# Turning and dividing attention heads two groups at a time, and reordering the start of the feed-forward passes

## Chip, cores and metric

One core of one Trainium2 chip runs the whole kernel. The metric is the device time of one execution in microseconds, as the median of several runs.

## The reference

```
x = x + 0.5 * ffn(layernorm(x))      # 8 sequences of 256 tokens, 256 features
x = x + attention(layernorm(x))      # 16 heads of 16, keys and values in 4 groups, causal
x = x + 0.5 * ffn(layernorm(x))

ffn:  route = sigmoid(x @ router_w); each token goes to its best of 8 experts
      out = (silu(x @ gate_w[e]) * (x @ up_w[e])) @ down_w[e] * max(route)
attention: softmax(q k^T / 4, causal) v, per head; output heads side by side
```

## The kernel before

Tokens are sorted by expert into tiles of up to 128; a feed-forward pass runs at least 17 tiles, each gathered, normalised on VectorE, turned on TensorE, copied by ScalarE, multiplied with gate, up and down weights, and scattered. The routing of the last three sequences and the slots of the further tiles are worked out on VectorE beside the first tiles. Attention runs a loop of 32 steps, one per sequence and group of four heads: scores for the next step, maxima for later steps, exponentials on ScalarE, masks on GpSimd, then the product with the values. That product has features on the partitions; ScalarE copies it to `OT`, TensorE turns it back to tokens on the partitions in the next step, and VectorE divides by the sum of the exponentials and adds to `xt` one step later. The semaphore `a_x3` counts the added groups, and the next turn waits for it, since both use one bank. The last steps of the loop also carry the routing of the second feed-forward pass.

Of the kernel before, what the change touches and what calls it, by code (L numbers as in the profile page):

```python
# [24 lines left out]
P = 128  # L25
# [35 lines left out]
WARM_FRONT = 7  # L61
WARM_WAIT = 12
PHASE_TILES = ((0, TA), (TA, NT))
NV = 11
XG, OB, QB, VB = NE, 4, 3, 4
FIRST_B = (5, 6)
FIRST = 5
# [3 lines left out]
LOGIT_ROUNDS = ((0, 4), (4, 5), (5, 8))  # L71
SIDE = (0, 2)
FINAL = B - 1
NQV = 4
QW = 64
NQB = S // QW
LATE = NH // 4 * B - 7


# [3 lines left out]

CONSTB = {"identb": P, "before": P, "ones": P, "iota": P, "toks": NT * 2, "mask": HG * P}
CONSTB_AT = dict(zip(CONSTB, np.cumsum([0] + list(CONSTB.values())[:-1]).tolist()))
# [39 lines left out]
def constants():  # L125

    p = np.arange(P)
    f = np.zeros((P, CONST_N), np.float32)
    b = np.zeros((P, CONSTB_N), np.float32)

    def put(a, at, name, v):
        v = np.asarray(v, np.float32).reshape(-1, np.asarray(v).shape[-1])
        a[:, at[name]:at[name] + v.shape[1]] = v

    put(f, CONST_AT, "ident", np.eye(P))
    put(f, CONST_AT, "desc", NE - np.arange(NE)[None])
    put(f, CONST_AT, "lower", (np.arange(NE)[None, :] < np.arange(NE)[:, None]).reshape(1, -1))
    put(f, CONST_AT, "srow", np.arange(NSB)[None])
    put(f, CONST_AT, "base", P * np.arange(NE)[None])
    put(f, CONST_AT, "end", P * (np.arange(NE)[None] + 1))  # L140
    put(f, CONST_AT, "over", P * (NE - 1 - np.arange(NE)[None]))

    put(f, CONST_AT, "prow", p[:, None])
    col = np.arange(2 * P // 4)
    put(f, CONST_AT, "pick", (p[:, None] % P // 32 % TB == col[None] // NE % TB) &
        (p[:, None] % 32 // NE == col[None] // (TB * NE)) & (p[:, None] % NE == col[None] % NE))
    toks = np.zeros((P, NT, 2))
    toks[:, :, 0] = P * np.arange(NT)[None] - PAD
    toks[:, :, 1] = p[:, None]
    put(b, CONSTB_AT, "toks", toks.reshape(P, -1))  # L150
    put(b, CONSTB_AT, "identb", np.eye(P))
    put(b, CONSTB_AT, "before", p[:, None] < p[None, :])
    put(b, CONSTB_AT, "ones", np.ones((1, P)))
    put(b, CONSTB_AT, "iota", p[None, :])
    half = np.arange(QW)
    put(b, CONSTB_AT, "mask", np.tile(np.where(half[None, :] > half[:, None], NEG, 0.0), (P // QW, HG * P // QW)))
    return f, b


def macaron(nc, x, wq, bq, wkv, bk, bv, router, wall, constf, constb, onerow,  # L160
            out):
    with ExitStack() as ctx:
# [107 lines left out]

        k32 = sb("k32", [NG * D, S])
        kr = sb("kr", [NG * D, S])
        vT = sb("vT", [P, S])
        kp = JV[0:NG * D, 0:2 * 3 * S].rearrange("p (r k s) -> p r k s", r=2, k=3)
# [8 lines left out]
        J1 = PTf[:, 0:NT * NV * NSB // 2].bitcast(BF16).rearrange("p (t k j) -> p t k j", t=NT, k=NV)  # L283
        OT = sb("OT", [P, 2, S])
        wide = xnrT[:].rearrange("p c s -> p (c s)")[:, 0:C * SLOTS * 32].rearrange("p (c q n) -> p c q n", c=C, q=SLOTS)
        turned = OT
        own = xnrT
        rc = sb("rc", [P, TB, HG])
        at = sb("at", [P, TB, HG * D])

# [216 lines left out]
        def round_stats_done(b, seen):  # L507
            nc.vector.wait_ge(a_x3, NG * B if b == FINAL else NG * b)
            for t in range(TB * (b - 1), NT if b == FINAL else TB * b):
# [54 lines left out]
        def ln_transpose(k, b, ps):  # L564
# [5 lines left out]
            else:  # L570
                nc.tensor.wait_ge(a_x3, NG * (b + 1))
            src = xn[:, b % 2] if k == 1 else xt[:, TB * b:TB * b + TB]
# [124 lines left out]
        def write_rows(eng, b):  # L697

            eng.wait_ge(a_x3, NG * (b + 1))
            eng.dma_start(rows[S * b:S * b + S, :].rearrange("(t p) f -> p t f", p=P),  # L700
# [170 lines left out]
        def warm(n=WARM, ps=bank[3]):  # L871

            for i in range(n):
                nc.tensor.matmul(ps[:], identb, cstb("mask"), start=True, stop=True)

# [142 lines left out]
        def ffn_pool(l, seen):  # L1018
            p = nc.gpsimd
            p.wait_ge(s_ia[l], 2)  # L1020
            if l == 1:
                rows_written(p, 0)
            for j in range(FIRST):
                gather(l, j)
            ahead = NE
            for j in range(1, NP - 1 if l == 0 else NP):
# [137 lines left out]
        def ffn_pe(l):  # L1164
# [4 lines left out]
            for j in range(NP):  # L1169
# [14 lines left out]
                if j + 1 < NP:  # L1184
                    ffn_transpose(l, j + 1)
                if j == SIDE[l] + 4:
                    rest_slots_pe(l, bank[4])
# [10 lines left out]
        def ffn_act(l):  # L1198
# [34 lines left out]
            for j in range(NP):  # L1233
                if j == 0:
                    copy_tile(0)
                    if l == 1:
                        ln_evacuate(2, B - 1, bank[4])
# [21 lines left out]
        def ffn_dve(l, seen):  # L1259
# [42 lines left out]

            ahead = SIDE[l] + 4
            for j in range(NP):
# [18 lines left out]
                if j == SIDE[l]:  # L1323
                    rest_places(l, seen, bank[7])
                if j == SIDE[l] + 1:
                    rest_positions(l, seen)
# [3 lines left out]
                if j == SIDE[l] + 3:  # L1330
                    rest_values(l, (1, 2, 3))
                if j == SIDE[l] + 4:
                    slots(l, 1, seen, bank[4])
                if j == SIDE[l] + 5:
                    rest_experts(l, seen)
                if j >= 1:
                    finish(j - 1)


# [268 lines left out]
        def a_values_copy(n):  # L1608
            a = nc.scalar
            a.wait_ge(a_o, n + 1)  # L1610
            if n >= 2:
                a.wait_ge(a_ot, n - 1)
            a.copy(OT[:, n % 2, :], bank[5][:, (n % 2) * S:(n % 2) * S + S]).then_inc(a_os, 1)

        def heads_bank(n):

            return bank[3] if n >= LATE and n % 2 else bank[7]

        def a_heads_pe(n):
            pe = nc.tensor  # L1620
            pe.wait_ge(a_os, n + 1)
            if n > LATE:
                pe.wait_ge(a_x3, n - 1)
            elif n == LATE:
                pe.wait_ge(a_am, 3 * NG * B)
            elif n >= 1:
                pe.wait_ge(a_x3, n)
            for i in range(TB):
                last = pe.transpose(heads_bank(n)[:, i * P:(i + 1) * P], OT[:, n % 2, i * P:(i + 1) * P], ident)  # L1629
            last.then_inc(a_ot, 1)  # L1630


        def heads(n):
            return heads_bank(n)[:, 0:S].rearrange("p (t h d) -> p t h d", t=TB, h=HG)

        def a_heads_sum(n, seen):
            nc.vector.wait_ge(a_ot, n + 1)
            mark(nc.vector.reciprocal(rc[:], heads(n)[:, :, :, D]), seen)

        def a_heads_div(n, seen):  # L1640
            nc.vector.wait_ge(dve, seen[0])
            mark(nc.vector.tensor_tensor(at[:].rearrange("p t (h d) -> p t h d", h=HG), heads(n)[:, :, :, 0:D],
                                         rc[:].unsqueeze(3).to_broadcast([P, TB, HG, D]), ALU.mult), seen)

        def a_heads_add(n, seen):
            b, g = divmod(n, NG)
            nc.vector.wait_ge(dve, seen[0])
            xs = xt[:, TB * b:TB * b + TB, HG * D * g:HG * D * (g + 1)]
            nc.vector.tensor_tensor(xs, xs, at[:], ALU.add).then_inc(a_x3, 1)
# [30 lines left out]
        def attention_pe():  # L1680
# [46 lines left out]
            for n in range(NG * B):  # L1727
# [29 lines left out]
                if g == 0 and b + 3 < B:  # L1757
                    if n >= 2:
                        pe.wait_ge(a_x3, n - 1)
                    a_proj_q(b + 3)  # L1760
                    a_proj_kv(b + 3)
                if g == 0 and b == B - 3:

                    pe.wait_ge(s_ls, b - 1)
                    warm(5, bank[6])
                if n == LATE + 2:
                    first_ranks_pe(1, bank[4], bank[4][:, P:])
                if n == LATE + 4:
                    first_slots_pe(1, bank[4][:, P:])
                if n >= 1:  # L1770
                    pe.wait_ge(a_q32, min(b + 4, B))
                    a_heads_pe(n - 1)
                if g == 3 and b + 4 < B:
# [3 lines left out]
                    ln_transpose(1, b + 4, bank[6])  # L1777
            a_heads_pe(NG * B - 1)
            pe.wait_ge(s_ls, B - 1)
            ffn_pe(1)  # L1780

# [99 lines left out]
        def _(a):  # L1881
# [12 lines left out]
            logits_turn(2)  # L1894
            route_exp(0, 1)
            ffn_act(0)
# [56 lines left out]
        def _(v):  # L1953
# [62 lines left out]
            for n in range(NG * B):  # L2016
                b, g = divmod(n, NG)
                prep = b + 3 < B
                if g == 1 and prep:
                    a_split_k(b + 3)  # L2020
                if n >= 2:
                    a_heads_sum(n - 2, seen)
                for c in chunks(n, 0):
                    a_max_dve(c)
                if n >= 2:
                    a_heads_div(n - 2, seen)
                if g == 2 and 1 <= b < B - 2:
                    round_stats_done(b, seen)
                if g == 1 and prep:
                    a_split_v(b + 3)  # L2030
                if n >= 2:
                    a_heads_add(n - 2, seen)
                for c in chunks(n, 1):
# [23 lines left out]
                if n == LATE + 5:  # L2057
                    slots(1, 0, seen, bank[4][:, P:])
            for n in (NG * B - 2, NG * B - 1):
                a_heads_sum(n, seen)  # L2060
                a_heads_div(n, seen)
                a_heads_add(n, seen)
            ffn_dve(1, seen)
# [62 lines left out]
```

## Time and profile before

| what | us |
|---|---|
| median of 3 runs (lowest, highest) | 397.83 (397.76, 398.15) |
| profiled execution, its own time | 397.72 |
| its span | 396.0 |
| busy in the span: TensorE, VectorE, GpSimd, ScalarE | 357.7, 233.6, 173.9, 142.7 |
| chain that ended last: TensorE, VectorE, DMA | 65%, 13%, 7% |

The first pass takes the span up to about 117 us, the attention from there to about 285, the second pass the rest. PE is TensorE's products, DVE is VectorE, ACT ScalarE, POOL GpSimd. Products are pipelined, so the busy time of TensorE is not time at its peak. A line such as L1103 is line 1103 of the kernel before; in brackets stands the idle time ahead of an instruction and what ended it.

### The profile page before, as it was taken

What the parts mean: (1) busy time and instruction counts of PE and PEld (TensorE: products, weight loads), DVE (VectorE), ACT (ScalarE), POOL (GpSimd) and SP (SyncE); (2) the same over time, 40 slices, a digit from 0 to 9 for tenths busy, and PEclk for the clock granted to TensorE, in tenths of its full rate; (3) what the DMA queues carried; (4) which work ended last, traced back from release to release, by engine and by line L of the source; (5) the groups of instructions that cost most, each with busy time, mean ns of one, the idle gap of its engine ahead of it and who ended that gap; (6) DMA issues with size and microseconds to landing.
All of it is one profiled execution on the core that took longest, in us unless ns stands there. A gap on an engine that the chain in (4) does not pass through costs nothing.

```text
span 396.0 us, 8468 instructions
## 1 busy us (share of the span) xinstructions
PE 357.7 (90%) x3145; PEld 291.5 (74%) x3149; DVE 233.6 (59%) x746; ACT 142.7 (36%) x300; POOL 173.9 (44%) x305
## 2 busy tenths in 40 slices
PE   8579999999999678899999999798799999999980
PEld 4349999999966346577667676565599999999670
DVE  5887864222233666887886868579847874232220
ACT  3221111111110334586776867467343111111110
POOL 2040433564212243468778756467802424662111
PEclk9789999999999998999999999899899999999995
DMA  8978861259601644423605425100300111399000
GB/s 269 410 252 303 292 228 50 80 180 320 261 22 60 200 106 82 99 47 63 116 26 115 78 53 109 34 17 28 100 22 27 41 41 53 100 363 340 33 21 17
DMA packets 28099, 50.07 MB, mean 126 GB/s; under 512 B 4812, under 2 KB 21584, under 8 KB 27026
## 3 DMA queue, kind: packets, MB, share of 16 engines
q1 hardware_dynamic: 20082, 24.89, 22.7%
q0 software_dynamic: 4592, 21.76, 15.7%
q10 hardware_dynamic: 3376, 2.80, 2.4%
q8 instruction: 27, 0.44, 0.5%
q14 instruction: 22, 0.18, 0.2%
HBM read 34.95 MB, written 6.82 MB: 105 GB/s over the span
## 4 chain that ended last, share of the span: by engine, by line
PE 65%; DVE 13%; DMA 7%; issue 6%; SPq 3%; POOL 2%; ACT 1%; ACTq 1%; POOLq 0%; DVEq 0%
PE bank L1103 26%; PE bank L1129 13%; PE bank L1518 4%; PE bank L1346 3%; PE bank L1568 3%; DVE mxa L1535 2%; PE bank L1600 2%; DMA area<-x2d 2%; PE bank L1065 2%; PE bank L1093 2%; PE bank L576 2%; DMA area<-x 2%; PE bank L1629 1%; DMA x2d<-area,sidx 1%; PE bank L658 1%
## 5 line engine op out<-in xcount | busy, mean ns | idle before, releaser
L1103 PEld LDWEIGHTS bank<-area,W 128*128 128x128 f32 x1024 | 119.9, 193 | 3.9 <-ACT area L1206 2.5
L1103 PE MATMUL bank<-area,W 128*128 128x128 f32 x1024 | 120.7, 276 | 1.9 <-ACT area L1206 1.9
L1283 DVE TENSOR_TENSOR area<-area,bank 128x512 f32<-128x512 f32 x34 | 23.3, 687 | 69.4 <-issue 46.5
L1129 PE MATMUL bank<-W,area 128*128 128x256 f32 x256 | 60.9, 381 | 0.2 <-DVE area L1268 0.2
L1578 ACT ACTIVATE area<-bank 128x512 f32<-128x512 f32 x96 | 52.8, 597 | 19.2 <-PE bank L1568 18.9
L1535 DVE TENSOR_REDUCE mxa<-bank 128x2 f32<-128x512 f32 (+2 forms) x96 | 51.9, 546 | 9.9 <-PE bank L1522 9.8
L1217 ACT ACTIVATE area<-bank 128x512 f32<-128x512 f32 x34 | 20.3, 597 | 97.3 <-PE bank L1103 90.9
L1587 POOL TENSOR_SCALAR_AFFINE_SELECT area<-area 128x512 f32<-128x512 f32 x64 | 41.1, 652 | 32.2 <-ACT area L1578 32.0
L1129 PEld LDWEIGHTS bank<-W,area 128*128 128x128 f32 x256 | 46.1, 190 | 6.2 <-issue 1.2
L951 POOL DMA_INDIRECT x2d<-area,sidx x17 | 16.9, 996 | 59.4 <-DVE area L1268 55.7
L951 POOL DMA_INDIRECT out<-area,sidx x17 | 17.0, 1002 | 58.8 <-DVE area L1268 56.7
L1518 PE MATMUL bank<-area 96*128 96x192 bf16 (+3 forms) x256 | 34.2, 238 | 3.6 <-DMA area<-JV 2.5
L1568 PE MATMUL bank<-area 97*128 97x256 bf16 x192 | 35.4, 275 | 0.0
L1268 DVE SCALAR_TENSOR_TENSOR area<-bank,ms,area 128x256 f32<-128x256 f32 x34 | 16.4, 481 | 27.7 <-PE bank L1129 25.2
L1206 ACT COPY area<-bank 128x256 f32<-128x256 f32 x34 | 12.6, 372 | 48.0 <-PE bank L1065 48.0
L1518 PEld LDWEIGHTS bank<-area 96*128 96x128 bf16 x256 | 17.8, 100 | 14.0 <-issue 5.1
L939 POOL DMA_INDIRECT area<-x,gidx x18 | 17.6, 976 | 14.0 <-DVE sidx L765 8.9
L1522 PE MATMUL bank<-cb 128*128 128x128 bf16 (+1 forms) x96 | 23.3, 243 | 0.0
L1600 PE MATMUL bank<-area,V 128*32 128x256 f32 x256 | 20.9, 398 | 1.4 <-issue 1.2
L939 POOL DMA_INDIRECT area<-rows,gidx x18 | 18.2, 1012 | 7.1 <-issue 5.0
L584 ACT COPY area<-bank 128x512 f32<-128x512 f32 x16 | 9.4, 585 | 31.0 <-PE bank L576 31.0
L576 PE MATMUL bank<-cf,area 128*128 128x128 f32 x96 | 16.7, 301 | 4.2 <-DVE area L561 3.2
(209 smaller groups left out, 529.9 us busy)
## 6 DMA issues: line engine op xcount, KB each, us to landing
W<-wall SPq DMA_DIRECT2D x24, 512.0 KB, 6.3
area<-area SPq DMA_DIRECT2D x42, 128.0 KB, 3.8
area<-x SPq DMA_DIRECT2D x8, 256.0 KB, 5.4
area<-x2d SPq DMA_DIRECT2D x8, 256.0 KB, 6.1
rows<-area ACTq DMA_DIRECT2D x8, 256.0 KB, 2.7
area<-JV SPq DMA_DIRECT2D x40, 32.0 KB, 3.5
area<-area SPq DMA_DIRECT2D x12, 64.0 KB, 2.6
area<-x,gidx POOLq DMA_INDIRECT x18, 2.8
```

The costliest lines, as they stand in the source:

```text
L576: last = nc.tensor.transpose(o[:, c, i * P:(i + 1) * P], src[:, i, c * P:(c + 1) * P], ident)
L939: nc.gpsimd.indirect_dma_start(dst, None, table, bass.IndirectOffsetOnAxis(ap=gidx[:, bass.ds(j, 1)], axis=0)).then_inc(done, 16)
L951: nc.gpsimd.indirect_dma_start(ffn_out[l], bass.IndirectOffsetOnAxis(ap=sidx[:, bass.ds(t, 1)], axis=0), ob[:, j % OB, :], None, bounds_ch ...
L1103: last = pe.matmul(ps[:, i * P:(i + 1) * P], W[:, w:w + P], xT[:, j % 2, c, :], start=(c == 0), stop=(c == C - 1))
L1129: last = pe.matmul(y, hT[:, n % 2, i, :], W[:, bass.ds(off + at, H)] if mixed(n) else W[:, off + at:off + at + H], start=(i == 0), stop=(i ...
L1283: v.tensor_tensor(out, sil[:, n % 2, :], bank[2 + n % 2][:], ALU.mult).then_inc(f_h[l], 1)
L1518: pe.matmul(o[:, 2 * P * h + at:2 * P * h + at + w], Qs[0:KROWS, r, 2 * g + h, i, :], Ks[0:KROWS, r, g, 0:w], start=(h == 0 and at == 0), ...
L1535: v.tensor_reduce(out[:, :, 3 - u], o[:, :, 0:(4 - u) * QW], AX.X, ALU.max).then_inc(a_am, 1)
L1568: last = pe.matmul(o, Ks[0:KROWS + 1, r, g, k0:k0 + P], Qs[0:KROWS + 1, r, 2 * g + h, i0:i0 + 2].rearrange("p i (m q) -> p i m q", m=2), s ...
L1578: a.activation(PT[:, n % 2, u * 512:(u + 1) * 512], bank[u][:], ACT.Exp, scale=D ** -0.5).then_inc(a_e, 1)
L1587: p.affine_select(out=src, in_=src, compare_op=ALU.is_ge, fill=0.0, base=0, pattern=[[0, HG], [1, P]], channel_multiplier=-1).then_inc(a_p ...
L1600: pe.matmul(bank[5][32 * h:32 * h + 32, c0:c0 + S].rearrange("p (u q) -> p u q", u=2), V[:, b % VB, 0, g, :], early[:, h], start=True, sto ...
```

## The change

Two groups of heads become one pair: `OT` has four buffers, TensorE turns both groups of a pair into one full bank in every even step, and VectorE takes reciprocal, division and sum for both at once in every odd step; `a_x3` counts pairs. Into the first pass go these moves: ScalarE copies the first tile before it does the exponential of the routing, VectorE finishes tiles 0 and 1 ahead of the steps that work out positions, one-hots and values, the slots are one tile later, and two quarters of the values come after the finish. GpSimd starts its first gathers when the gather indices are written, and waits for the scatter indices afterwards. Fillers for TensorE (products whose result is not used) are added, three ahead of the ranks and nine ahead of the second pass. The mask constant is half as wide, and `k32` and `vT` share a buffer.

```diff
-FIRST_B = (5, 6)
+FIRST_B = (6, 6)
+SLOT_STEP = (5, 6)
+PAIRS = NG // 2
+LATE_PAIR = (LATE + 1) // 2
...
-        OT = sb("OT", [P, 2, S])
+        OT = sb("OT", [P, 4, S])
...
-        rc = sb("rc", [P, TB, HG])
-        at = sb("at", [P, TB, HG * D])
+        rc = sb("rc", [P, TB, 2 * HG])
+        at = sb("at", [P, TB, 2 * HG * D])
...
         def ffn_pool(l, seen):
             p = nc.gpsimd
-            p.wait_ge(s_ia[l], 2)
+            p.wait_ge(s_ia[l], 1)
...
                 gather(l, j)
+            p.wait_ge(s_ia[l], 2)
...
                     copy_tile(0)
-                    if l == 1:
+                    if l == 0:
+                        route_exp(0, 1)
+                    else:
                         ln_evacuate(2, B - 1, bank[4])
...
+                first = l == 0 and 1 <= j <= 2
+                if first:
+                    finish(j - 1)
                 if j == SIDE[l] + 1:
                     rest_positions(l, seen)
...
                 if j == SIDE[l] + 3:
-                    rest_values(l, (1, 2, 3))
-                if j == SIDE[l] + 4:
+                    rest_values(l, (1,) if l == 0 else (1, 2, 3))
+                if j == SLOT_STEP[l]:
                     slots(l, 1, seen, bank[4])
-                if j == SIDE[l] + 5:
+                if j == SLOT_STEP[l] + 1:
                     rest_experts(l, seen)
-                if j >= 1:
+                if j >= 1 and not first:
                     finish(j - 1)
+                if l == 0 and j == SIDE[l] + 3:
+                    rest_values(l, (2, 3))
...
-        def a_heads_pe(n):
+        def a_heads_pe(k):
             pe = nc.tensor
-            pe.wait_ge(a_os, n + 1)
-            if n > LATE:
-                pe.wait_ge(a_x3, n - 1)
-            elif n == LATE:
+            pe.wait_ge(a_os, 2 * k + 2)
+            if k > LATE_PAIR:
+                pe.wait_ge(a_x3, k - 1)
+            elif k == LATE_PAIR:
                 pe.wait_ge(a_am, 3 * NG * B)
-            elif n >= 1:
-                pe.wait_ge(a_x3, n)
+                pe.wait_ge(a_x3, k - 1)
+            elif k >= 1:
+                pe.wait_ge(a_x3, k)
             for i in range(TB):
-                last = pe.transpose(heads_bank(n)[:, i * P:(i + 1) * P], OT[:, n % 2, i * P:(i + 1) * P], ident)
+                for m in range(2):
+                    at_ = (2 * i + m) * P
+                    last = pe.transpose(heads_bank(k)[:, at_:at_ + P], OT[:, (2 * k + m) % 4, i * P:(i + 1) * P], ident)
             last.then_inc(a_ot, 1)
...
-                if n >= 1:
+                if n >= 2 and n % 2 == 0:
                     pe.wait_ge(a_q32, min(b + 4, B))
-                    a_heads_pe(n - 1)
+                    a_heads_pe(n // 2 - 1)
...
-            a_heads_pe(NG * B - 1)
+            a_heads_pe(PAIRS * B - 1)
             pe.wait_ge(s_ls, B - 1)
+            warm(WARM_LAST, bank[2])
             ffn_pe(1)
...
-                if n >= 2:
-                    a_heads_sum(n - 2, seen)
+                pair = n >= 3 and n % 2 == 1
+                if pair:
+                    a_heads_sum(n // 2 - 1, seen)
                 for c in chunks(n, 0):
                     a_max_dve(c)
-                if n >= 2:
-                    a_heads_div(n - 2, seen)
+                if pair:
+                    a_heads_div(n // 2 - 1, seen)
```

## Rows read from the trace of the kernel before

**Rows 1.** Timeline of TensorE, first and second pass: start us, us, instruction, [idle before].

```profile
24.73 0.44 PE L1065 MATMUL bank<-cf,area 128*128 128x128 f32 x2 [0.57 <-DVE area L1256]
...
27.37 3.84 PE L1103 MATMUL bank<-area,W 128*128 128x128 f32 x32 [1.77 <-ACT area L1206]
...
285.06 0.66 PE L1065 MATMUL bank<-cf,area 128*128 128x128 f32 x2 [1.78 <-DVE area L1256]
...
286.36 4.67 PE L1103 MATMUL bank<-area,W 128*128 128x128 f32 x32
```

**Rows 2.** Windows: busy time of each engine from 186 to 235 us.

```profile
186.00:235.00 49.00, 47.00 (x511) 34.47 (x510) 38.07 (x120) 34.40 (x78) 35.99 (x79) 1.00 0.41 79
```

**Rows 3.** Groups of VectorE, 186 to 235 us: busy us, mean ns, idle before.

```profile
L1649 DVE TENSOR_TENSOR area<-area,at 128x128 f32<-128x128 f32 x12 | 4.3, 359 | 0.3
L1642 DVE TENSOR_TENSOR at<-bank,rc 128x128 f32<-128x128 f32 x12 | 3.3, 277 | 0.0
L1638 DVE RECIPROCAL rc<-bank 128x8 f32<-128x8 f32 x12 | 2.4, 197 | 0.3
```

## What I predict

> Where the change acts, three things bound the kernel. In the first feed-forward pass TensorE stood idle for 1.77 us until ScalarE had copied the first tile, a copy that queued behind the exponential of the routing; the first gate product began at 27.37 us [rows 1]. The copy needs only the turn that ended at 25.17, so with the copy first the product can begin near 25.6. VectorE's routing work then has about as much slack as it needs, because two tiles are finished ahead of the long index steps; I take 2.0 us off, and the weights should be there.
>
> In the attention loop TensorE is busy 47.00 of 49.00 us, VectorE 38.07 [rows 2]. VectorE divides and adds one group of heads in 197 + 277 + 359 ns [rows 3], 833 ns. By the same rows a pair should cost an estimated 1.15 us instead of 1.67, about 0.5 saved per pair, but nearly all of it lies beside TensorE, which turns as many columns as before. What lies on the path is only the wait of a turn for the preceding add, which now has a step of slack: at most the 2.00 us of idle in these 49 us, and I count 1.3 us over the whole loop. At the end of the loop VectorE carries the routing of the second pass and the chain of waits follows it; there the pairs save about 1.0 us.
>
> Before the second pass TensorE idles 1.78 us, and its first gate product takes 4.67 us against 3.84 for the one at 27.37 [rows 1]. Nine filler products bridge the wait and should give back about 1.0 us.
>
> The sum is 2.0 + 1.3 + 1.0 + 1.0 = 5.3 us. The strongest way to the other side: the turned pairs come as one burst of four turns in every second step and hold back scores and exponentials, VectorE's longer divide delays the maxima that TensorE waits for, and the fillers overrun; half a microsecond in each of 16 pairs would eat the gains and end at 400 us.
>
> I predict 392.5 us, range 389.5 to 395.8; faster by over 0.2% 0.90, within 0.2% 0.04, slower by over 0.2% 0.06.

## The result and the profile after

The changed kernel takes 394.06 us (median of 4 runs, 393.13 to 395.01) against 397.99 us for the kernel before in the same series (397.76 to 399.79). The ratio is 0.991, with a 95% interval from 0.9882 to 0.9938: faster by about 3.6 to 3.9 us. The forecast was 392.5 us with a range from 389.5 to 395.8. The profiled execution of the changed kernel took 395.01 us, its slowest, with a span of 393.3.

Where the time went is read by cutting both spans at the same instructions: the first tile's turn, the turn of the 17th tile, the first product with the values, the 18th and 22nd of them (the loop has 32), the last, and the turn of the second pass's second tile. The windows below are those of the kernel before: start and end, length, then busy time of TensorE, its weight loads, VectorE, ScalarE and GpSimd, the granted clock of TensorE, the DMA share and GB/s.

```profile
0.00:24.73 24.73, 17.66 (x154) 9.88 (x156) 18.11 (x80) 6.73 (x13) 6.35 (x15) 0.86 0.87 316
24.73:115.01 90.28, 88.16 (x687) 81.41 (x687) 43.13 (x134) 16.93 (x34) 32.43 (x33) 1.00 0.59 206
115.01:166.58 51.57, 42.91 (x291) 29.68 (x289) 31.65 (x92) 17.49 (x35) 16.82 (x40) 0.97 0.40 101
166.58:235.85 69.27, 66.96 (x721) 49.09 (x721) 54.14 (x168) 49.40 (x112) 50.46 (x107) 1.00 0.39 74
235.85:252.09 16.24, 13.56 (x158) 9.48 (x159) 11.71 (x37) 9.56 (x21) 9.52 (x24) 0.96 0.38 79
252.09:281.49 29.40, 26.87 (x341) 19.08 (x341) 24.70 (x85) 20.17 (x44) 19.51 (x48) 0.96 0.09 29
281.49:290.87 9.38, 7.48 (x59) 6.65 (x59) 6.32 (x29) 3.29 (x6) 4.58 (x5) 0.82 0.33 98
290.87:396.00 105.13, 94.07 (x746) 86.27 (x744) 43.82 (x127) 19.08 (x37) 34.24 (x35) 0.96 0.28 98
```

The same windows of the changed kernel:

```profile
0.00:25.68 25.68, 19.62 (x154) 11.21 (x155) 17.69 (x80) 6.73 (x13) 6.11 (x15) 0.87 0.84 299
25.68:113.81 88.13, 87.91 (x686) 81.38 (x686) 43.31 (x134) 17.04 (x34) 34.20 (x34) 1.00 0.59 212
113.81:166.43 52.62, 44.80 (x292) 30.62 (x290) 31.67 (x92) 17.50 (x35) 17.59 (x40) 0.94 0.40 99
166.43:236.58 70.15, 67.10 (x722) 49.03 (x722) 52.65 (x144) 49.86 (x113) 50.58 (x107) 1.00 0.38 73
236.58:251.28 14.70, 13.11 (x157) 9.12 (x159) 10.78 (x28) 9.14 (x21) 9.68 (x24) 1.00 0.44 88
251.28:279.70 28.42, 26.02 (x344) 18.56 (x344) 24.01 (x72) 20.53 (x45) 19.45 (x47) 1.00 0.09 30
279.70:288.00 8.30, 7.73 (x68) 6.07 (x68) 5.67 (x25) 3.29 (x6) 4.91 (x5) 1.00 0.36 111
288.00:393.30 105.30, 94.08 (x746) 86.28 (x744) 44.07 (x129) 19.08 (x37) 34.19 (x35) 0.96 0.28 98
```

Line by line the lengths change by +0.95, -2.15, +1.05, +0.88, -1.54, -0.98, -1.08 and +0.17 us, together -2.7, the difference of the two spans. The first pass (second line) gains 2.15 and TensorE is then busy 87.91 of its 88.13 us. The first half of the loop (fourth line) is 0.88 us longer, although VectorE works 1.49 us less in it. The two stretches behind it are 1.54 and 0.98 us shorter, the start of the second pass 1.08. The third line holds none of the work that the change moves, and of the first only GpSimd's wait ahead of its first gathers is changed; both vary by about as much among the kernels below.

In the timeline of TensorE the four rows that answer to [rows 1] are these:

```profile
25.68 0.44 PE L1071 MATMUL bank<-cf,area 128*128 128x128 f32 x2
...
26.58 3.84 PE L1109 MATMUL bank<-area,W 128*128 128x128 f32 x32
...
283.48 0.38 PE L1071 MATMUL bank<-cf,area 128*128 128x128 f32 x2
...
284.32 3.84 PE L1109 MATMUL bank<-area,W 128*128 128x128 f32 x32
```

The 1.77 us of idle ahead of the first gate product are gone: turn to product takes 0.90 us instead of 2.64. The second pass's first gate product takes 3.84 us instead of 4.67, with no idle ahead of its turn. VectorE's three groups, 186 to 235 us, which answer to [rows 3]:

```profile
L1666 DVE TENSOR_TENSOR area<-area,at 128x256 f32<-128x256 f32 x6 | 3.5, 583 | 0.1
...
L1658 DVE TENSOR_TENSOR at<-bank,rc 128x256 f32<-128x256 f32 x6 | 2.5, 415 | 0.0
...
L1654 DVE RECIPROCAL rc<-bank 128x16 f32<-128x16 f32 x6 | 1.5, 250 | 0.9 <-PE bank L1645 0.9
```

A pair takes 250 + 415 + 583 = 1,248 ns instead of 1,666. So VectorE did get its 0.42 us per pair. In the window that answers to [rows 2] it works 36.73 us instead of 38.07, and TensorE 46.46 instead of 47.00, which is more idle and not less:

```profile
186.00:235.00 49.00, 46.46 (x509) 34.23 (x506) 36.73 (x102) 34.16 (x78) 35.69 (x77) 1.00 0.40 79
```

### The profile page after: what moved, and what is told of

It is laid out like the page before. It is cut to its first block, busy times and chain, and to the rows that moved or that the text cites. A ratio compares the mean times of both kernels' runs of the same rounds, so it can differ in the third digit from the quotient of the medians.

```text
span 393.3 us, 8424 instructions
## 1 busy us (share of the span) xinstructions
PE 360.4 (92%) x3155; PEld 292.3 (74%) x3161; DVE 229.9 (58%) x698; ACT 143.2 (36%) x300; POOL 176.7 (45%) x305
## 4 chain that ended last, share of the span: by engine, by line
PE 77%; DVE 7%; DMA 3%; POOL 3%; issue 3%; SPq 2%; ACT 1%; ACTq 1%; POOLq 0%; DVEq 0%
PE bank L1109 29%; PE bank L1135 14%; PE bank L1531 4%; PE bank L1359 4%; PE bank L581 3%; PE bank L1581 3%; PE bank L1613 3%; PE bank L1071 2%; PE bank L1099 2%; DMA area<-JV 2%; PE bank L879 2%; POOL area L1600 2%; PE bank L1645 2%; DVE mxa L1548 2%; PE bank L663 1%
## 5 line engine op out<-in xcount | busy, mean ns | idle before, releaser
L1548 DVE TENSOR_REDUCE mxa<-bank 128x2 f32<-128x512 f32 (+2 forms) x96 | 51.0, 549 | 10.3 <-PE bank L1535 9.2
L1600 POOL TENSOR_SCALAR_AFFINE_SELECT area<-area 128x512 f32<-128x512 f32 x64 | 42.1, 666 | 30.4 <-ACT area L1591 30.2
L956 POOL DMA_INDIRECT x2d<-area,sidx x17 | 17.7, 1043 | 55.3 <-DVE area L1276 41.0
L581 PE MATMUL bank<-cf,area 128*128 128x128 f32 x96 | 17.6, 312 | 4.7 <-DVE area L566 2.9
```

What stands on the lines that cost most here:

```text
L581: last = nc.tensor.transpose(o[:, c, i * P:(i + 1) * P], src[:, i, c * P:(c + 1) * P], ident)
L956: nc.gpsimd.indirect_dma_start(ffn_out[l], bass.IndirectOffsetOnAxis(ap=sidx[:, bass.ds(t, 1)], axis=0), ob[:, j % OB, :], None, bounds_ch ...
L1548: v.tensor_reduce(out[:, :, 3 - u], o[:, :, 0:(4 - u) * QW], AX.X, ALU.max).then_inc(a_am, 1)
L1600: p.affine_select(out=src, in_=src, compare_op=ALU.is_ge, fill=0.0, base=0, pattern=[[0, HG], [1, P]], channel_multiplier=-1).then_inc(a_p ...
```

## Why the loop did not gain: two chains

The chain of waits of the kernel before, through one sequence of four steps (start us, us, what):

```profile
202.10 0.69 DVE mxa L1535
202.79 0.20 DVE at L1642
...
205.22 0.13 DVE mT L1554
...
207.44 0.30 DVE area L1649
...
207.88 0.41 PE bank L1629 x2
...
217.35 0.44 PE bank L1629 x2
...
218.32 0.69 DVE mxa L1535
```

And of the changed kernel:

```profile
201.82 0.69 DVE mxa L1548
202.52 0.33 DVE at L1658
...
205.21 0.14 DVE mT L1567
...
205.40 0.66 PE bank L581 x4
...
217.21 0.66 PE bank L1645 x4
...
218.40 0.69 DVE mxa L1548
```

Before, the chain stays on VectorE from 202.10 to 207.74, and what hands it to TensorE is the add that the next turn waits for. The change does remove that hand-over. But the chain then leaves VectorE 2.4 us earlier, at the copy of the row of maxima (L1567), for which TensorE's turn of the finished sequence (L581) waits, and from there it runs on TensorE, which has the same work as before. The pair's longer division and add stand ahead of that copy: 3.53 us from 201.82 to 205.35, instead of 3.25. Its four turns stand behind the projection on the chain: 0.66 us instead of 0.44. From the copy to the projection the chain is only 0.14 shorter (205.40 to 214.49, against 205.35 to 214.63 by the same chains, with 0.05 of issue). So 0.28 + 0.22 - 0.14 = 0.36 us more in this sequence: 16.58 instead of 16.22. Not every sequence pays that. Counted from the first product with the values of one sequence to that of the next, the second sequence is 0.41 us shorter (16.59 instead of 17.00), the third and fourth are 0.37 and 0.36 longer, and 17 steps together 0.88.

The loop's loss does not reach the end of the attention either. Behind it TensorE waits for the last sequence's stacks, the split queries and keys that SyncE's transfers lay on top of each other. In the timeline of TensorE, first of the kernel before, then of the changed one:

```profile
250.43 0.39 PE L1518 MATMUL bank<-area 96*128 96x256 bf16 x2 [2.48 <-DMA area<-JV]
...
252.09 1.13 PE L1600 MATMUL bank<-area,V 128*32 128x256 f32 x8
```

```profile
250.22 0.39 PE L1531 MATMUL bank<-area 96*128 96x256 bf16 x2 [1.51 <-DMA area<-JV]
```

The product that ends this wait begins 83.85 us after the first product with the values in the kernel before and 83.79 in the changed one, and between 83.77 and 83.86 in all eight profiled kernels, with pairs and without. With the pairs TensorE reaches the wait 0.91 us later and waits 0.97 less, 1.51 instead of 2.48. So the shorter wait is no gain of the pairs: the time lost in the loop comes out of it. Why the stacks land at the same moment is open. SyncE begins to issue these transfers 73.31 us after that first product instead of 72.45, and one of its issues takes 1.43 us instead of 2.06; no run changed this alone.

At the end of the loop the chain of the kernel before runs for long stretches over VectorE's routing and divisions, for instance here:

```profile
275.69 1.47 DVE R L750 x2
```

In the changed kernel it runs over GpSimd's masks (L1600) and reciprocal roots (L448):

```profile
264.42 1.18 POOL area L1600 x2
...
271.56 0.90 POOL rs L448
```

## The experiments

The kernels are compared by the same stretches of their profiled executions (us), beside their times. "First pass" runs from the first turn to the 17th tile's, "loop" from the first product with the values to the 18th, "stacks" from there to the 22nd (the wait for the last sequence's stacks lies in it), "tail" to the last, "start of second" to the second tile's turn.

| kernel | first pass | loop | stacks | tail | start of second | ratio to before (95%) |
|---|---|---|---|---|---|---|
| before | 90.28 | 69.27 | 16.24 | 29.40 | 9.38 | 1 |
| changed | 88.13 | 70.15 | 14.70 | 28.42 | 8.30 | 0.991 (0.9882 to 0.9938) |
| copy first alone | 88.87 | 69.25 | 15.67 | 30.01 | 9.60 | 0.9983 (0.9955 to 1.001) |
| all moves of the first pass | 88.07 | 69.27 | 15.57 | 30.01 | 9.75 | 0.9923 (0.9886 to 0.996) |
| fillers alone | 90.40 | 69.25 | 15.57 | 30.01 | 8.09 | 0.9959 (0.9932 to 0.9985) |
| pairs alone | 90.29 | 70.14 | 14.71 | 29.64 | 9.62 | 1.0006 (0.9982 to 1.003) |
| changed, pairs undone | 88.13 | 69.26 | 16.10 | 29.49 | 8.09 | 0.9916 (0.9886 to 0.9946) |
| changed, no rank fillers | 88.11 | 70.14 | 14.69 | 29.62 | 8.30 | 0.9932 (0.9907 to 0.9958) |

### The copy first, alone

The kernel before with this edit:

```diff
             logits_turn(2)
-            route_exp(0, 1)
             ffn_act(0)
...
                     copy_tile(0)
-                    if l == 1:
+                    if l == 0:
+                        route_exp(0, 1)
+                    else:
```

> The kernel before, with only ScalarE's order changed: the first tile's copy ahead of the exponential of the routing of the last three sequences. Theory A (the first pass's gain is kept to the end): the gap from the first tile's turn to the first gate product falls from 2.64 us to about 0.9, as in the changed kernel (25.68 to 26.58), and VectorE's finish of tile 0 behind the positions still holds TensorE; about 396.3 us against 398.0. Theory B (the gain is swallowed where the attention starts, since the changed kernel was 1.19 us ahead at the end of the first pass and 0.15 ahead at the first product with the values): no change, within 0.3 us of the kernel before.

Measured: 397.62 us (before 397.88 in this series). The gap from turn to product fell to 0.90 us, as theory A expected, and the first pass by 1.41 us. The time itself is not settled by this run: its interval holds both theories. TensorE's timeline shows what the copy alone leaves:

```profile
41.07 1.97 PE L1129 MATMUL bank<-W,area 128*128 128x256 f32 x8 [0.51 <-DVE area L1270]
```

The second down product still waits for VectorE's finish of tile 0, which comes behind 3.9 us of positions (36.58 to 40.40 us).

### All moves of the first pass

To the edit above come the early finish of tiles 0 and 1, what makes room for it (slots one tile later, values split), and GpSimd's earlier start of its first gathers. The diff shows, of these edits to the kernel before, those in VectorE's queue:

```diff
...
+                first = l == 0 and 1 <= j <= 2
+                if first:
+                    finish(j - 1)
                 if j == SIDE[l] + 1:
                     rest_positions(l, seen)
...
-                    rest_values(l, (1, 2, 3))
-                if j == SIDE[l] + 4:
+                    rest_values(l, (1,) if l == 0 else (1, 2, 3))
+                if j == SLOT_STEP[l]:
...
-                if j >= 1:
+                if j >= 1 and not first:
                     finish(j - 1)
+                if l == 0 and j == SIDE[l] + 3:
+                    rest_values(l, (2, 3))
```

> The kernel before with all moves of the first pass (copy first, tiles 0 and 1 finished early, slots one tile later, values split, first gathers after the gather indices alone), without pairs and fillers. Theory A: from the first turn to the fourth gate product 16.6 us instead of 18.7, so 2.1 us less, about 395.9. Theory B: at most 0.3 us less, the rest lost at the start of the attention.

Measured: 395.45 us (before 397.88). The first pass took 88.07 us, 2.21 less, and this time the interval lies wholly below 1. In the timeline of TensorE the same down product follows without a wait:

```profile
40.17 1.89 PE L1131 MATMUL bank<-W,area 128*128 128x256 f32 x8
```

Theory B falls: at least 1.6 us (1 - 0.996 of 397.9) of the gain reach the end. The first pass yields 1.41 us by the copy and 0.80 by the other moves, which were not tried one by one; the wait of 0.51 us shown above is most of the 0.80.

### The fillers alone

The kernel before with three fillers ahead of the ranks and nine ahead of the second pass:

```diff
                 if n == LATE + 2:
+                    warm(WARM_RANKS, bank[4])
                     first_ranks_pe(1, bank[4], bank[4][:, P:])
...
             pe.wait_ge(s_ls, B - 1)
+            warm(WARM_LAST, bank[2])
             ffn_pe(1)
```

> The kernel before with only the fillers for TensorE added (three ahead of the ranks, nine ahead of the second pass). Theory A: the stretch from the last product with the values to the second tile's turn falls from 9.4 us to about 8.3, since the clock is granted in full there and the first gate product takes 3.8 us instead of 4.67; about 396.9. Theory B: the fillers fall on the path and take back what the clock gives, no change.

Measured: 396.22 us (before 397.88), theory A. TensorE's timeline at the start of the second pass:

```profile
282.48 2.11 PE L876 MATMUL bank<-cb 128*128 128x512 bf16 x9
...
285.26 3.84 PE L1105 MATMUL bank<-area,W 128*128 128x128 f32 x32
```

The first tile's turn begins at 284.42, 3.57 us after the last product with the values (280.85), as in the kernel before (281.49 to 285.06), so the nine fillers take only time that was idle, and the product behind them runs in 3.84 us. The three ahead of the ranks change nothing here: the tail takes 30.01 us with them, as it does without them in the two kernels above.

### The pairs alone

The changed kernel, with the moves of the first pass and both sets of fillers taken out (the edits above reversed).

> The changed kernel without the moves of the first pass and without the fillers: only the pairs of head groups with four buffers, and the buffers that make room for them. Theory A: the loop of attention takes 0.36 us more per sequence of four steps (16.58 instead of 16.22), about 0.9 us more from the first to the eighteenth product with the values, and gets back under 1 us at its end; within 1 us of the kernel before, 397.3 to 398.8. Theory B (pairs are the main gain): the wait for the last sequence's stacks and the end of the loop get shorter by over 2 us, and the time falls to about 396 or lower.

Measured: 398.74 us (before 397.88), ratio 1.0006: theory A. The loop is 0.87 us longer. At its end it gets back 1.29 us, from the 18th product with the values to the last, more than the "under 1 us" of theory A. The stacks are 1.53 shorter than in the profile of before and 0.86 shorter than with fillers alone, the tail is 0.24 longer and 0.37 shorter by the same two. Loop, stacks and tail together take 114.49 us, against 114.83 to 114.93 in the five kernels without pairs, so the pairs alone save about 0.4 us there. In its tail the clock falls, in the windows of this kernel:

```profile
272.77:278.54 5.77, 3.82 (x39) 2.59 (x36) 4.73 (x12) 2.36 (x6) 5.29 (x11) 0.74 0.00 1
```

### The changed kernel with the pairs undone

The kernel before with the moves of the first pass and the fillers.

> The changed kernel with the pairs undone: the moves of the first pass and both sets of fillers, groups of heads turned and divided one by one as before. Theory A (the pairs are worth nothing: in the run with pairs alone the ratio was 1.0006): as fast as the changed kernel, ratio near 0.991, about 394.3 us; the stretch from the first product with the values to the second tile's turn takes the 122.9 us of the kernel with fillers alone. Theory B (the pairs are worth something only together with the fillers, since that stretch takes 121.6 in the changed kernel, 122.9 with fillers alone and 124.1 with pairs alone): slower than the changed kernel by about 1.3 us, ratio near 0.994, about 395.6.

Measured: 394.68 us (before 398.06), ratio 0.9916, against 0.991 for the whole change. So the gain is there without the pairs, as theory A has it. The stretch from the first product with the values to the second turn took 122.94 us, the 122.9 expected, and the changed kernel's 121.57 is shorter; the time does not show that difference, but the interval, up to 0.9946, does not exclude theory B's 0.994 either.

### The changed kernel without the rank fillers

```diff
                 if n == LATE + 2:
-                    warm(WARM_RANKS, bank[4])
                     first_ranks_pe(1, bank[4], bank[4][:, P:])
```

> The changed kernel without the three fillers ahead of the ranks; the nine ahead of the second pass stay. Theory A (in the loop's last steps the pairs leave TensorE idle long enough for the clock to fall, as it did from 273 to 277 us with pairs alone, and the three fillers prevent it): the clock is granted at half for about 3.4 us near 271 to 276 us, the stretch from the 22nd to the last product with the values takes about 29.6 us instead of 28.4, and the kernel is about 1.2 us slower than the changed one, 395.3. Theory B: the three fillers only stand ahead of the ranks and cost 0.4 us, so without them the stretch is no longer and the time stays within 0.4 us of 394.1.

Measured: 395.55 us (before 398.06), ratio 0.9932. The trace is theory A's: the tail takes 29.62 us, and the granted clock is 0.74 from 270.54 to 276.28 us, as with pairs alone. Read in steps of 0.4 us it is 0.50, the lower of its two levels (1.2 GHz), from 273.6 to 276.4 us; with pairs alone it is so from 275.6 to 278.8, later than the 273 to 277 of the expectation. TensorE's timeline of this kernel:

```profile
273.27 1.08 PE L1613 MATMUL bank<-area,V 128*32 128x256 f32 x8 [1.92 <-issue]
```

In the timeline of the changed kernel the same product takes 0.64 us:

```profile
274.54 0.64 PE L1613 MATMUL bank<-area,V 128*32 128x256 f32 x8 [1.10 <-issue]
```

By time, 0.9932 against 0.991, the three fillers look worth about 0.9 us, but the intervals overlap.

## Why the prediction came near, and where it failed

The main cause of the gain is the first pass. With all its moves (ScalarE's copy of the first tile ahead of the exponential of the routing, VectorE's finish of the first two tiles ahead of its index work and what makes room for it, GpSimd's first gathers earlier) and neither pairs nor fillers, the kernel took 395.45 us against 397.88 (ratio 0.9923). The second cause is the fillers: alone they brought 396.22 us (0.9959). The pairs of head groups, which give the change its name, brought nothing that the times show: alone 398.74 us (1.0006, from 0.9982 to 1.003), and the change without them took 394.68 us (0.9916), as good as the whole (0.991) within what was measured. The ratios of the two effective parts multiply to 0.9882, near the 0.9916 of both together. The profiles named below are of eight kernels: before, changed, and six with parts of the change.

- **First pass, forecast 2.0 us off: it held.** From the first turn to the 17th tile's turn the changed kernel takes 88.13 us instead of 90.28. With only ScalarE's copy moved the stretch is 1.41 us shorter, and TensorE's second down product then waits 0.51 us for VectorE's finish of the first tile. With all the moves that wait is gone, and TensorE is busy 87.91 of 88.13 us.
- **Fillers ahead of the second pass, forecast 1.0 us off: it held.** From the last product with the values to the second tile's turn the changed kernel takes 8.30 us instead of 9.38. TensorE had been idle 1.78 us there and the granted clock of the stretch was 0.82; with the fillers it is 1.00, and the first gate product takes 3.84 us instead of 4.67. The Trainium skill's page "TensorE: Matmul & The Clock Gate", section "HAM oscillation — how this bites in real kernels", tells of products that start at the lower clock after TensorE has waited for a transfer; here it waited for VectorE, and the trace agrees, with 4.67 us after the wait and 3.84 with the fillers in it.
- **Attention loop, forecast 1.3 us off: this step failed, and with the wrong sign.** The forecast said that what lies on the path is only the wait of a turn for the preceding add, and counted TensorE's idle time as gain. The wait for the add did go. TensorE then waits for VectorE at the copy of the row of maxima instead, and the pair's longer division and add stand ahead of that copy, while its four turns stand behind the projection. The loop became longer, 70.15 us instead of 69.27 for 17 steps, 0.36 in the sequence that was followed step by step, and with pairs alone 70.14. VectorE's 0.42 us per pair (1,248 ns instead of 1,666; the forecast said about 0.5) were saved beside the path. The loss did not count either: TensorE next waits for the last sequence's stacks (its split queries and keys, laid out by transfers), which end its wait 83.77 to 83.86 us after the first product with the values whether there are pairs or not, and that wait shrank from 2.48 to 1.51 us. The forecast's own adverse case, delayed maxima and a burst of turns, was the right mechanism with too large a price: 0.36 us per two pairs and not half a microsecond in each.
- **End of the loop, forecast 1.0 us off by the pairs: about 0.4 us in the profiles, and not by the reason given.** From the 18th product with the values to the last, pairs alone take 44.35 us instead of 45.64, but most of that is the shorter wait that the loop's 0.87 us had paid for. From the first product with the values to the last, pairs alone take 114.49 us against 114.83 to 114.93 in the five kernels without pairs, so about 0.4 us less. The whole change takes 113.27. The other 1.2 us come with the three fillers ahead of the ranks, which the forecast did not price: the whole change without these three takes 114.45 us, with TensorE's granted clock at 0.74 in 5.74 us near the end, where the changed kernel shows 1.00. The forecast put the gain on VectorE's routing; with the pairs the chain runs over GpSimd's masks and reciprocal roots instead.
- **The sum, in part luck.** The five stretches that the forecast was about give -2.15 + 0.88 - 1.54 - 0.98 - 1.08 = -4.87 us in the profiles, near the 5.3 forecast, while the times show 3.6 to 3.9. The two terms for the attention, 1.3 + 1.0, meet 1.64 us in the profiles (114.91 to 113.27), most of it by the three fillers left out of the sum; the times do not resolve it.
- **Two stretches outside the forecast.** In the profiled execution 0.95 us were lost before the first turn and 1.05 between the first pass and the loop. The first turn came at 24.65 to 24.75 us in the three kernels without the earlier copy and at 25.40 to 25.79 in the five with it, but the copy runs only afterwards (26.16 us in the changed kernel). In four of the five, early products already run slower: the changed kernel's first three turns of incoming sequences take 1.09, 1.09 and 1.12 us, the kernel before's 0.80, 0.63 and 0.63. In the fifth, with the first pass's moves alone, they take 0.63, and the granted clock up to the first turn is 0.80 instead of 0.86. Why these executions differ there is open. The stretch between varies from 50.87 to 52.76 us over the eight kernels, with and without each part, and its two longest, 52.62 (the changed kernel) and 52.76, are the two with a granted clock of 0.94; the others have 0.97 to 1.00.

What stays open besides is whether pairs and fillers together are worth more than the fillers. In the profiles from the first product with the values to the second turn the whole change takes 121.57 us and the change without pairs 122.94; the times, 394.06 and 394.68, are from two series and do not settle it. Nor do they settle the three fillers ahead of the ranks: without them the whole change took 395.55 us (0.9932), and its interval overlaps that of the whole.

## What to carry to other kernels

Count a removed wait as gain only up to the next wait behind the same engine: follow the chain of waits past the one that goes, and ask which work of the engine that now does more at once stands ahead of it. Then follow it to the next thing that the bottleneck waits for: here stacks that landed at the same moment swallowed what the loop had lost. Fusing two small operations into one can take less time than the two (here a division of 256 columns took 415 ns, two of 128 took 277 each), but it puts the whole of the fused one ahead of everything behind it in the queue; here the copy that TensorE waits for came 0.28 us later in the chain. Put a short copy that starts the bottleneck ahead of whatever the same engine would wait for: in the kernel before ScalarE stood idle for 5.95 us, until 26.81, for the input of its exponential, while the turn that its copy needed had ended at 25.17.

## What the runs showed of the hardware

TensorE's clock did not follow the length of the last wait alone. Before, TensorE waits 2.48 us for the last stacks and the next product with the values takes 1.13 us instead of 0.64. In the changed kernel the wait is 1.51 us and that product takes 0.65. With the pairs the clock falls near the loop's end instead (0.74 granted, 1.08 us for a product after 1.92 us of waiting), unless the three fillers ahead of the ranks stand 4.9 us ahead of that product (269.63 and 274.54 us); the wait is then 1.10 us. But in the kernel before the first pass's first gate product took 3.84 us behind a wait of 1.77, and the second pass's took 4.67 with a wait of 1.78 ahead of the turn before it. Of the eight profiled kernels only the changed one shows 1.00 in every stretch from the loop's first product with the values to the second tile's turn.

Some of GpSimd's small operations take longer where VectorE runs large bf16 operations. In the timeline of GpSimd of the changed kernel a multiplication of 2 elements per partition took 0.19 us and, a little later, 0.76:

```profile
270.73 0.19 POOL L445 TENSOR_TENSOR nw<-rs 128x2 f32<-128x2 f32 x1
...
274.30 0.76 POOL L445 TENSOR_TENSOR nw<-rs 128x2 f32<-128x2 f32 x1
```

VectorE's comparison (L755) ran from 273.01 to 275.01 us. From 225 us to the second pass's start, in all eight profiles, every such operation over 0.45 us (0.64 to 1.04, two or three in each) overlaps that comparison or VectorE's other large bf16 operation, just ahead of it (L742 in the changed kernel). That the one stretches the other was not tried by itself.
